# Row maxima of attention turned unsplit and placed by one transfer; rows of three FFN chunks turned by VectorE in blocks

**Profiler page.** How to read it: one execution, slowest core, us unless ns; L and a number is a source line. 1 busy time by engine, 2 the same in 40 slices (tenths; PEclk the granted TensorE clock), 3 DMA queues, 4 the chain that set the end, 5 groups by cost and what they waited for, 6 DMA issues and landing times.

```text
span 526.3 us, 7958 instructions
## 1 busy us (share of the span) xinstructions
PE 494.8 (94%) x2711; PEld 363.5 (69%) x2711; DVE 297.7 (57%) x452; ACT 254.7 (48%) x453; POOL 246.6 (47%) x309
## 2 busy tenths in 40 slices
PE   4799999999999999999699999999999999999994
PEld 3775656665656666556368888888888888888883
DVE  6737879888888877789623333425244333432224
ACT  1046778888888878787632223222232222232221
POOL 6746476766675866344123143432525225341222
PEclk9959999999999999999999999999999999999998
DMA  6946877878897857771105000140001500012002
GB/s 170 215 102 170 239 200 220 245 209 223 249 242 199 213 157 202 199 215 44 42 0 201 1 1 0 61 179 0 0 0 60 179 0 0 14 66 80 1 0 82
DMA packets 39154, 61.58 MB, mean 117 GB/s; under 512 B 4609, under 2 KB 24145, under 8 KB 38609
## 3 DMA queue, kind: packets, MB, share of 16 engines
q1 hardware_dynamic: 37696, 59.31, 39.8%
q10 hardware_dynamic: 1424, 1.84, 1.7%
HBM read 35.40 MB, written 17.04 MB: 100 GB/s over the span
## 4 chain that ended last, share of the span: by engine, by line
PE 49%; DVE 2%; issue 0%; DVEq 0%; ACT 0%
PE gu_ps L1242 31%; PE acc_ps L1253 15%; PE gu_ps L1092 1%; DVE low_table L718 1%; PE o_ps L1075 1%; DVE y_sb L827 0%; PE t_ps L1061 0%; PE tr_ps L1083 0%; DVE y_sb L831 0%; DVE attn L708 0%; DVE hid L820 0%; DVE silu L815 0%; DVEq L126 0%; ACT probs L896 0%; DVE rden L703 0%
## 5 line engine op out<-in xcount | busy, mean ns | idle before, releaser
L896 ACT ACTIVATE probs<-t_ps 128x512 f32<-128x512 f32 x256 | 148.0, 597 | 37.8 <-PE t_ps L1061 23.5
L695 DVE TENSOR_REDUCE negmax<-s_ps 128x4 f32<-128x1024 f32 x128 | 150.6, 1217 | 23.7 <-PE s_ps L1043 23.5
L1242 PE MATMUL gu_ps<-xt_hi,w_sb 128*128 128x512 f32 x352 | 139.1, 395 | 0.4 <-DVE hid L820 0.4
L1242 PE MATMUL gu_ps<-xt_lo,w_sb 128*128 128x512 f32 x352 | 139.0, 395 | 0.0
L636 POOL TENSOR_TENSOR hid_lo<-hid,hid_hi 128x512 fp32r<-128x512 f32 x44 | 57.0, 1295 | 144.4 <-ACT hid_hi L995 144.4
L1061 PE MATMUL t_ps<-q_st,keys 67*128 67x512 f32 x256 | 111.8, 452 | 5.0 <-DMA q_st<-m_rows 3.3
L815 DVE SCALAR_TENSOR_TENSOR silu<-th,gu_ps 128x512 f32<-128x512 f32 x44 | 30.3, 688 | 136.8 <-ACT th L987 136.8
L1043 PE MATMUL s_ps<-keys,q_st 65*128 65x256 f32 x512 | 84.6, 288 | 1.3 <-DMA q_st<-qt_parts 1.3
L1043 PEld LDWEIGHTS s_ps<-keys,q_st 65*128 65x128 f32 x512 | 80.2, 194 | 6.7 <-issue 1.7
L987 ACT ACTIVATE th<-gu_ps,half_gs 128x512 f32<-128x512 f32 x44 | 30.3, 689 | 108.5 <-PE gu_ps L1242 108.5
L1242 PEld LDWEIGHTS gu_ps<-xt_hi,w_sb 128*128 128x128 f32 x352 | 66.1, 188 | 17.3 <-issue 0.8
(11 more groups left out here) (77 smaller groups left out, 441.4 us busy)
## 6 DMA issues: line engine op xcount, KB each, us to landing
q_st<-qt_parts SPq DMA_DIRECT2D x120, 128.0 KB, 3.9
w_scratch<-weights SPq DMA_DIRECT2D x16, 528.0 KB, 4.6
w_sb<-w_scratch SPq DMA_DIRECT2D x16, 528.0 KB, 4.9
x_scratch<-x_ring SPq DMA_DIRECT2D x8, 512.0 KB, 3.7
c_res<-x_scratch SPq DMA_DIRECT2D x4, 1024.0 KB, 5.3
out<-y_sb SPq DMA_DIRECT2D x16, 256.0 KB, 2.0
x_ring<-x SPq DMA_DIRECT2D x7, 512.0 KB, 5.8
k_raw<-ctx_t SPq DMA_DIRECT2D x28, 128.0 KB, 2.9
```

The lines of the kernel that those rows point to most:

```text
L695: dve.tensor_reduce(negmax[u % 2][:, 4 * t:4 * t + 4], s_ps[t % 2][:, :, :], AX.X, ALU.max, negate=True).then_inc(max_done, 1)
L896: act.activation(probs[n % PSLOTS][:, :], t_ps[j % 2][:, :], ACT.Exp, scale=RSCALE).then_inc(exp_done, 1)
L1242: mm = pe.matmul(gu_ps[slot][:, half, :], as_kind(w[:, k, i * P:(i + 1) * P]), as_kind(part[:, k, :]), start=(k == 0 and part is xt_hi), s ...
```

**Starting point.**

| What | us |
|---|---|
| median of three runs (lowest, highest) | 529.45 (528.78, 532.77) |
| profiled execution: its own time | 528.13 |
| profiled execution: span | 526.3 |
| busy TensorE / VectorE / ScalarE / GpSimd | 494.8 / 297.7 / 254.7 / 246.6 |
| 0 to 30 us: busy TensorE; granted clock | 18.15; 0.96 |
| 30 to 60 us: busy TensorE; granted clock | 29.55; 0.81 |
| 90 to 120 us: busy TensorE / VectorE / ScalarE | 29.02 / 24.90 / 24.92 |
| 240 to 255 us: busy TensorE / VectorE | 12.18 / 14.54 |
| 326 to 388 us (second chunk): busy TensorE / VectorE | 62.00 / 22.70 |

**Task.**

```python
qh = q.reshape(B, S, KV, G, D).transpose(0, 2, 3, 1, 4)
scores = jnp.einsum('bkgsd,bktd->bkgst', qh, kh) / scale
weights = jax.nn.softmax(scores, axis=-1)
out = jnp.einsum('bkgst,bktd->bkgsd', weights, vh)
...
g = jnp.einsum('th,ih->ti', xf, gate_w) * gate_s
u = jnp.einsum('th,ih->ti', xf, up_w) * up_s
hdn = jax.nn.silu(g) * u
out = jnp.einsum('ti,hi->th', hdn, down_w) * down_s
...
x = x + jnp.tanh(g_xattn[0]) * _L0_xattn_ref(_layernorm(x, axis=-1), ctx_512, ctx_512)
x = x + jnp.tanh(g_ffn[0]) * _L0_ffn_ref(_layernorm(x, axis=-1), L0_ffn_gate_w, ...)
```

**Modification.**

- Maxima: TensorE turns the unsplit maxima; VectorE copies the turned rows out of PSUM as the high part and subtracts for the low part (`maxima_rows`). The tile has a third, zeroed row between them, and one transfer places all three. GpSimd's `split_maxima` goes. The first unit's maxima are turned one pair of scores earlier and placed ahead of the last query transfers and of two loads.
- Weights: the first copy starts in unit 2 instead of unit 0. The four pieces that VectorE checks were all checked in unit 29; now one each in units 22, 23, 25 and 26.
- Feed-forward: in chunks two to four VectorE turns the normed rows in blocks of 32 by 32, sixteen calls of sixteen blocks per chunk, four behind each of hidden tiles 6 to 9; ScalarE and VectorE split them from SBUF. The first tile of such a chunk has its eight high products ahead of the eight low ones, and runs ahead of the last down products of the chunk before.

```diff
-            def split_maxima(u):
-                pool.wait_ge(max_done, PAIRS * (u + 1))
...
-                pool.tensor_scalar(m_parts[u % 2][:, 0, :], negmax[u % 2][:, :], 1.0, 0.0, ALU.mult, ALU.add).then_inc(m_hi_done, 1)
...
-            def copy_maxima(u):
+            def maxima_rows(u):
                 dve.wait_ge(m_turned, u + 1)
...
+                high, low = (m_rows[u % 2][n * UH * ST:(n + 1) * UH * ST, :] for n in (0, MROWS - 1))
+                turned_maxima = tr_ps[0:UH * ST, 0:P]
+                dve.tensor_copy(high, turned_maxima).then_inc(m_hi_done, 1)
+                dve.wait_ge(m_hi_done, u + 1)
+                dve.tensor_tensor(low, turned_maxima, high.bitcast(F32), ALU.subtract).then_inc(m_copied, 1)
...
             def turn_maxima(u):
-                pe.wait_ge(m_lo_done, u + 1)
-                pe.transpose(tr_ps[0:2 * UH * ST, 0:P], m_parts[u % 2][:, :, :].rearrange("p a n -> p (a n)").bitcast(F32),
-                             ident[:, :]).then_inc(m_turned, 1)
+                pe.wait_ge(max_done, PAIRS * (u + 1))
+                pe.transpose(tr_ps[0:UH * ST, 0:P], negmax[u % 2][:, :], ident[:, :]).then_inc(m_turned, 1)
...
-            for k in range(UNITS):
+            for k in range(UNITS - 1):
                 pass_first_high(k)
             load_v(0)
-            sp.wait_ge(keys_done, 2)
-            load_k(1)
+            place_maxima(0)
+            pass_first_high(UNITS - 1)
             load_x(2)
-            place_maxima(0)
...
+                if u in MAXED:
+                    largest_low_word(MAXED[u])
...
-                    if b == LAST and k == 1:
-                        for n in range(SUMMED, WPIECES):
-                            largest_low_word(n)
...
+            def turn_blocks(c, n):
+                a, m = divmod(n, QUADS)
+                dve.wait_ge(c_normed, CT * (c + 1))
+                rows = c_norm[a * BLOCK:(a + 1) * BLOCK, :, :].rearrange("p t (k m j) -> p t k m j", k=KT, m=QUADS)[:, :, :, m, :]
+                cols = xt[m * BLOCK:(m + 1) * BLOCK, :, :].rearrange("p k (t a i) -> p t k a i", t=CT, a=QUADS)[:, :, :, a, :]
+                dve.transpose(cols, rows).then_inc(xt_turned, 1)
+            def row_low(c, k):
+                dve.wait_ge(xh_done, KT * c + k + 1)
+                dve.tensor_tensor(xt_lo[:, k, :], xt[:, k, :], xt_hi[:, k, :].bitcast(F32), ALU.subtract).then_inc(xl_done, 1)
...
+                    if not last and 6 <= i < 6 + QUADS:
+                        for m in range(QUADS):
+                            turn_blocks(c + 1, QUADS * (i - 6) + m)
                 if not last:
-                    rows_low(c + 1, 0, 1)
-                    rows_low(c + 1, 1, 0)
+                    for k in range(KT):
+                        row_low(c, k)
                 output(c)
...
+                if not last:
+                    act.wait_ge(xt_turned, QUADS * QUADS * (c + 1))
+                    for k in range(KT):
+                        act.activation(xt_hi[:, k, :], xt[:, k, :], ACT.Copy).then_inc(xh_done, 1)
                 hidden_high(c, IT - 1)
...
+                def first_gate_up(c):
+                    for part, done in ((xt_hi, xh_done), (xt_lo, xl_done)):
+                        for half, w in enumerate((gate_w, up_w)):
+                            for k in range(KT):
+                                if not half:
+                                    pe.wait_ge(done, KT * (c - 1) + k + 1)
+                                mm = pe.matmul(gu_ps[0][:, half, :], as_kind(w[:, k, 0:P]), as_kind(part[:, k, :]),
+                                               start=(k == 0 and part is xt_hi), stop=(k == KT - 1 and part is xt_lo))
+                    mm.then_inc(gu_done, 1)
...
+                    down(c, IT - 2)
                     if not last:
-                        free_slots(c, IT + 1)
-                        turn_rows(c + 1, 0, 1)
-                        free_slots(c, IT + 2)
-                        turn_rows(c + 1, 1, 0)
-                    down(c, IT - 2)
+                        pe.wait_ge(hid_done, IT * (c + 1))
+                        first_gate_up(c + 1)
                     down(c, IT - 1)
                     if not last:
-                        for i in range(LAG):
-                            gate_up(c + 1, i)
+                        gate_up(c + 1, 1)
```

More of the change, by code:

```diff
@@ L45 @@
 ZROW = NPART * D
-HIROW, LOROW = ZROW + 1, ZROW + 2
-SROWS, DROWS = ZROW + 1, ZROW + 3
+HIROW, MROWS = ZROW + 1, 3
+SROWS, DROWS = ZROW + 1, ZROW + 1 + MROWS
 VW = 32
@@ L55 @@
 HS = 3
+BLOCK = 32
+QUADS = P // BLOCK
 LAG = 2
@@ L82, with halves_summed @@
 W_ORDER += [("load", n) for n in range(WPIECES - WLEAD, WPIECES)]
+FIRST_MOVE = 2
 def weight_moves(b, k):
-    at = sum(2 if v % UNITS == 2 and v < 4 * UNITS else 1 for v in range(UNITS * b + k))
-    return W_ORDER[at:at + (2 if k == 2 and b < 4 else 1)] if b < B - 1 else []
-SUMMED = WPIECES - 4
+    u = UNITS * b + k
+    at = sum(2 if v % UNITS == 2 else 1 for v in range(FIRST_MOVE, u))
+    return W_ORDER[at:at + (2 if k == 2 else 1)] if FIRST_MOVE <= u < ALL - UNITS else []
 HALF = WIDE // 2
[L95 to L99, removed]
+MAXED = {22: 8, 23: 9, 25: 10, 26: 11}
+SUMMED = [n for n in range(WPIECES) if n not in MAXED.values()]
+def halves_summed(u):
+    if 8 <= u < 24:
+        return [u - 8]
+    return [2 * u - 36, 2 * u - 35] if 26 <= u < 30 else []
 HEAD = 2
@@ L108, in scored_in @@
     return [divmod(n, PAIRS) for n in range(first, min(first + PAIRS, PAIRS * UNITS * B))]
-def turned_early(u):
-    return u + 1
 def x_loaded(b):
@@ L147, in build @@
         low_words = [sb(top, f"low_words{h}", [P, HALF], BF16) for h in range(2)]
-        low_table = sb(top, "low_table", [P, 2 * SUMMED + WPIECES - SUMMED])
+        low_table = sb(top, "low_table", [P, 2 * len(SUMMED) + len(MAXED)])
         low_col = sb(top, "low_col", [P, 1])
@@ L177, in build @@
         negmax = [sb(att, f"negmax{h}", [P, UH * ST]) for h in range(2)]
-        m_parts = [sb(att, f"m_parts{h}", [P, 2, UH * ST], F32R) for h in range(2)]
-        m_rows = [sb(att, f"m_rows{h}", [2 * UH * ST, P]) for h in range(2)]
+        m_rows = [sb(att, f"m_rows{h}", [MROWS * UH * ST, P], F32R) for h in range(2)]
         s_ps = [ps(att, f"s_ps{h}", [P, 2 * ST, T]) for h in range(2)]
@@ L190, in build @@
         c_norm = sb(ffn, "c_norm", [P, CT, E])
+        xt = sb(ffn, "xt", [P, KT, CH])
         xt_hi = sb(ffn, "xt_hi", [P, KT, CH], F32R)
@@ L215, in build @@
         ones_set = sem("ones_set")
+        rows_zeroed = sem("rows_zeroed")
         first_turned = sem("first_turned")
@@ L237, in build @@
         m_hi_done = sem("m_hi_done")
-        m_lo_done = sem("m_lo_done")
         m_turned = sem("m_turned")
@@ L263, in build @@
         c_lo_done = sem("c_lo_done")
+        xt_turned = sem("xt_turned")
+        xh_done = sem("xh_done")
+        xl_done = sem("xl_done")
         gu_done = sem("gu_done")
@@ L343, in place_maxima @@
                 sp.wait_ge(m_copied, u + 1)
-                sp.dma_start(q_st[u % QSLOTS][HIROW:LOROW + 1, :, :].bitcast(F32), m_rows[u % 2][:, :]).then_inc(m_in[u % 2], 16)
+                sp.dma_start(q_st[u % QSLOTS][HIROW:DROWS, :, :].bitcast(F32),
+                             m_rows[u % 2][:, :].bitcast(F32)).then_inc(m_in[u % 2], 16)
             def load_weights(n):
@@ L378, in _, with load_scales @@
             sp.dma_start(gates[:, 1:2], g_ffn.partition_broadcast(P)).then_inc(gates_in, 16)
-            for k in range(UNITS):
+            for k in range(UNITS - 1):
                 pass_first_high(k)
             load_v(0)
-            sp.wait_ge(keys_done, 2)
-            load_k(1)
+            place_maxima(0)
+            pass_first_high(UNITS - 1)
             load_x(2)
-            place_maxima(0)
-            sp.dma_start(gs_col[:, :], gate_s).then_inc(scales_in, 16)
-            sp.dma_start(us_col[:, :], up_s).then_inc(scales_in, 16)
-            sp.dma_start(down_row[:, :], down_s.partition_broadcast(P)).then_inc(scales_in, 16)
+            def load_scales():
+                sp.dma_start(gs_col[:, :], gate_s).then_inc(scales_in, 16)
+                sp.dma_start(us_col[:, :], up_s).then_inc(scales_in, 16)
+                sp.dma_start(down_row[:, :], down_s.partition_broadcast(P)).then_inc(scales_in, 16)
             def step(b, k, first, last):
@@ L392, in step @@
                 norming = not last and b is not NORMS
+                if u == 0:
+                    place_maxima(1)
+                    sp.wait_ge(keys_done, 2)
+                    load_k(1)
                 if u + 4 < ALL:
                     pass_q(u + 4)
-                if turned_early(u) < ALL:
-                    place_maxima(turned_early(u))
+                if 0 < u < ALL - 1:
+                    place_maxima(u + 1)
                 if k == 0 and b >= 2:
@@ L403, in step @@
                     load_v(b + 1)
+                if b == 1 and k == 1:
+                    load_scales()
```

(131 more changed lines are left out.)

**Effect.** The edit cost 0.77% of the run time.

The changed kernel takes 532.37 us (median of 20 runs, 528.57 to 538.04), the kernel before 528.59 us (20 runs, 525.67 to 533.08). The ratio is 1.0077, with a 95% interval of 1.005 to 1.0105: slower by 0.8%, about 4 us, where 14 us less were forecast. Some executions fall in a slower state of the chip, with a lower granted clock; the ratios leave these out, the medians don't. The profiled execution has a span of 529.1 us (before 526.3).

A forecast was written before the change was run, and what follows sets the result against it. The prediction took the path to be TensorE's waits in attention and at the head, VectorE's weight checks ending attention, and busy TensorE in feed-forward. Savings of 4 + 4 + 2 + 4 = 14 us took 529.45 to about 515.0 us, between 508 and 522.

The forecast's parts named there:

- four places of the path: Attention, the head, the end of attention and the feed-forward stage were to save 4 + 4 + 2 + 4 = 14 us.
- The wait for the split maxima: In attention TensorE waits 7.7 us for maxima split by GpSimd; some waits move to other engines, 4 us saved.
- The head: First shifted product waits 3.3 us for its maxima; an earlier transfer saves 3 us, the stretch behind it 1 us.
- 1 us for the clock: At the head, the stretch behind the first maxima's wait, at granted clock 0.81, was to give 1 us.
- The checks of four weight pieces: At attention's end VectorE spends 4.64 us on four weight pieces; moving them into earlier units was to save 2 us.
- The feed-forward stage: Three batches of transposes leave busy TensorE, 5.2 us; low-part subtractions may cost 0.5 us per boundary, so 4 us remain.
- 0.5 us at each boundary: In feed-forward, four subtractions behind the last hidden tile, nearest row 1.04 us, may hold the low products 0.5 us.
- The way to slower that was named: VectorE's feed-forward block transposes at 3.5 us a call would give about 570 us; slower by over 1% had chance 0.04.

**Why the prediction was wrong.**

The main cause of the measured outcome: the change carried three orders that put new waits on the path in attention, and they cost more than its gains. With these three alone put back the kernel took 517.76 us, 0.9828 of the time before (0.9759 to 0.9896), where the change as it was measured 1.0077 (1.005 to 1.0105). That is 13 us, give or take 4. Freed of them, the gains come to some 9 us of the 14 forecast.

- **The step that failed is the list of what changes**, "four places of the path". The prediction priced four places that gain and put the schedule's other moves at nothing, without a reason. The first is batch 3's rows, loaded one unit later, while the shorter head made them needed sooner: VectorE waited 5.1 us for them, with the next maxima behind it in its order. Putting that load back gave 5.0 us. The second is TensorE's wait for the first chunk's low part, moved ahead of the whole last unit of attention: 2.4 us of waiting, with half clock behind it. Putting it back gave 6.6 us. The third is weight copies and scale loads, beside the loads that were there before, ahead of the small transfers of maxima, which took 6.42 and 5.32 us in two units where the median is 2.96; the old bulk schedule, with the scale loads a unit earlier, brought these two to 2.92 and 2.98 us, but the 2.1 us that it gave alone are within the noise. All three stand in the full difference of the two kernels, though the lines printed ahead show neither the load nor the wait.
- **The wait for the split maxima, 4 us counted** of the 7.7 us that TensorE waited for GpSimd's split. That wait left TensorE's list, but the transfer of the maxima came onto the path in its place. It grew from two rows to three (median 2.34 to 2.96 us), and TensorE waits 7.5 us for it. With the three orders put back it took 156.4 us from unit 5 to unit 27 against 158.6 before: 2.2 us, about half of the count.
- **The head, 3 us counted for the earlier transfer of the first maxima and 1 us for the clock.** Right in kind and too small: in the changed kernel's trace unit 0 started 2.6 us earlier and unit 1 7.3 us earlier, because the 13.7 us at half clock behind the old wait went as well.
- **The checks of four weight pieces, 2 us counted for moving them out of unit 29.** From unit 30 to unit 31 the kernel before took 11.2 us, the one with the three orders put back 7.8: 3.4 us less. The units whose VectorE work took the checks over got no longer (42.6 us from unit 22 to unit 28, 43.3 before).
- **The feed-forward stage, 4 us counted:** 5.2 us of transposes that leave TensorE, less 0.5 us at each boundary for the low parts. It gave 5.2 us in the trace, and the feed-forward part alone made the kernel 4.9 us faster (ratio 0.9908). The 0.5 us did not come: the subtraction took 0.68 us from SBUF, not 1.04, and behind the last hidden tile no wait shows.
- **The way to slower that was named, long block transposes, was the wrong one.** A call took 0.70 us; 2.5 us would have been the limit. The Trainium skill's "Vector Engine (DVE) Microarchitecture Reference", section 3.8, says that such a transpose sustains one element per cycle and lane; the trace is in line with that: 703 ns for 512 elements of a lane, next to 684 ns for the subtraction of as many.
- **The clock multiplied the losses.** A wait of TensorE of 2.4 us at the last unit was followed by 1.2 GHz from 263.1 to 270.0 us, in which sixteen products took 3.57 us instead of 1.85. The prediction took the clock into account only where it would gain.

**What to carry to other kernels.**

When a change shortens the path in one place, list every wait and transfer that the diff moves, gain or no gain, and ask of each whether its data now come in time for the earlier start. Look at when a small transfer that work depends on lands, if bulk is issued right ahead of it in its queue; a wait that guards one product should stand at that product and not at the head of the stage. Parts that gain and orders that lose can hide each other in one number, so put the orders back one by one.

**What the runs showed of the hardware.**

- Of the changed kernel's 32 transfers of maxima (24 KB each) 20 landed 2.66 to 3.12 us after their issue, ten 3.33 to 4.16 us, one 5.32 us and one, behind some 1.8 MB issued in the 6 us before it, 6.42 us. The Trainium skill's "DMA: Bandwidth & Descriptors", section "Queues, rings and completion order", says that each DMA engine consumes a queue's descriptors in ring order; these times agree with that, but no run here tells waiting in the ring from sharing the engines. The amount ahead does not settle it: in the kernel before, unit 4's transfer (16 KB) had some 1.7 MB issued between it and the transfer before it and took 2.42 us; with the feed-forward part alone changed, and the same order ahead of it, it took 5.02 us.
- The same transfer with two rows (16 KB) had a median of 2.34 us, with three rows 2.96 us.
- Stretches at half clock differ between kernels whose code is alike up to there: at 258.6 us one began in a kernel with the old attention (the feed-forward part alone changed) and none in the kernel before, so the price of one wait is not a fixed number.
